# Norm and projection rows kept in their PSUM banks until the gate and the sum with X read them

**Trace summary.** How to read it: one execution, slowest core, us unless ns; L and a number is a source line. 1 busy time by engine, 2 the same in 40 slices (tenths; PEclk the granted TensorE clock), 3 DMA queues, 4 the chain that set the end, 5 groups by cost and what they waited for, 6 DMA issues and landing times.

```text
span 2408.6 us, 39351 instructions
## 1 busy us (share of the span) xinstructions
PE 1952.2 (81%) x12456; PEld 1169.6 (49%) x12456; DVE 1762.8 (73%) x4446; ACT 1609.7 (67%) x3141; POOL 1594.4 (66%) x1169
## 2 busy tenths in 40 slices
PE   2776788888898989888898989898988888766553
PEld 1333445554545555555545455555555554544333
DVE  2369797978788797979788878979797978664100
ACT  2455586877778686778777776878686877654320
POOL 0000166878777786878787777778687878777772
PEclk8899999999999999999999999999999999966565
DMA  3240526465656566474746565665748474545343
GB/s 119 77 121 22 137 56 140 94 154 115 143 113 151 118 140 141 102 181 94 180 99 140 112 153 109 152 131 125 156 92 191 92 159 90 100 86 102 68 78 73
DMA packets 353530, 283.49 MB, mean 118 GB/s; under 512 B 48064, under 2 KB 323248, under 8 KB 351024
## 3 DMA queue, kind: packets, MB, share of 16 engines
q1 hardware_dynamic: 251952, 200.69, 29.1%
q0 software_dynamic: 101376, 80.29, 24.0%
HBM read 121.46 MB, written 119.28 MB: 100 GB/s over the span
## 4 chain that ended last, share of the span: by engine, by line
PE 37%; ACT 27%; DVE 19%; issue 8%; POOL 5%; DMA 3%; SPq 2%; POOLq 0%; DVEq 0%; ACTq 0%
PE psum L1578 11%; PE psum L1603 5%; DVE hots L1452 4%; PE psum L1814 3%; ACT L1075 3%; ACT hots L1179 3%; PE psum L1815 3%; POOL acc_dram L1043 3%; ACT XT L1228 3%; PE psum L1796 2%; ACT L1221 2%; ACT PH L1221 2%; PE psum L1612 2%; PE psum L1710 2%; ACT PH L1215 2%
## 5 line engine op out<-in xcount | busy, mean ns | idle before, releaser
L1043 POOL DMA_INDIRECT acc_dram<-Y,IDA x512 | 839.4, 1639 | 192.4 <-issue 159.9
L1023 POOL DMA_INDIRECT G<-rows_dram,IDX x512 | 572.0, 1117 | 498.0 <-issue 412.6
L1452 DVE TENSOR_SCALAR_CACHE_REDUCE hots<-A,cand 96x384 f32<-96x384 f32 x720 | 400.8, 604 | 21.1 <-ACT A L1168 16.2
L1578 PE MATMUL psum<-SQ,m_all 128*128 128x384 f32 x576 | 216.5, 499 | 38.9 <-ACT SQ L1085 30.2
L1578 PE MATMUL psum<-U,m_all 128*128 128x384 f32 x576 | 219.9, 511 | 13.2 <-DVE U L1377 7.0
L1565 DVE TENSOR_TENSOR Y<-psum,GT 128x256 f32<-128x256 f32 x256 | 108.0, 422 | 154.4 <-PE psum L1805 135.0
L1796 PE MATMUL psum<-PH,w1s 128*128 128x288 f32 x512 | 193.1, 461 | 28.1 <-ACT PH L1215 12.8
L1190 ACT ACTIVATE PH<-psum 128x256 f32<-128x256 f32 x256 | 97.2, 380 | 131.8 <-PE psum L1790 130.5
L1085 ACT ACTIVATE SQ<-psum 128x768 f32<-128x768 f32 x144 | 115.4, 801 | 91.9 <-PE psum L1578 86.2
L1603 PE MATMUL psum<-stack,wconv 96*32 96x384 f32 x1536 | 157.2, 538 | 17.4 <-DMA stack<-XS 17.4
L1805 PE MATMUL psum<-w2s,PH 128*128 128x128 f32 x1024 | 169.3, 291 | 0.0
(11 more groups left out here) (205 smaller groups left out, 4780.1 us busy)
## 6 DMA issues: line engine op xcount, KB each, us to landing
stack<-XS SPq DMA_DIRECT2D x384, 100.0 KB
rows_dram<-XT SPq DMA_DIRECT2D x16, 1296.0 KB
X<-in_x SPq DMA_DIRECT2D x16, 1152.0 KB, 8.1
acc_dram<-zero_dram SPq DMA_DIRECT2D x16, 1152.0 KB
acc_dram<-XT SPq DMA_DIRECT2D x16, 1152.0 KB
FT<-acc_dram SPq DMA_DIRECT2D x96, 192.0 KB, 3.3
FB<-acc_dram SPq DMA_DIRECT2D x96, 192.0 KB, 4.0
out<-OT SPq DMA_DIRECT2D x96, 192.0 KB
```

The lines of the kernel that those rows point to most:

```text
L1023: nc.gpsimd.indirect_dma_start(G[e % NG][:, c, :], None, rows_dram[of], bass.IndirectOffsetOnAxis(IDX[of][:, col:col + 1], 0)).then_inc(ga ...
L1043: nc.gpsimd.indirect_dma_start(acc_dram[to], bass.IndirectOffsetOnAxis(IDA[of][:, col:col + 1], 0), Y[e % NY][:, c, :], None, compute_op=A ...
L1452: last = v.tensor_scalar((GT1, EQ1, P1)[i], A[:], cand[:, i + 1:i + 2].bitcast(F32), 0.0, ALU.is_ge, ALU.add, accum_out=cnt[:, i:i + 1])
L1578: last = mm(psum[:, 2 * ps + a, 0:CH], weights, src[:, at + a * CH:at + (a + 1) * CH], start=True, stop=True)
```

**Timings so far.**

| what | value |
|---|---|
| median of 3 runs | 2410.05 us (2408.77 to 2410.18) |
| the profiled execution's own time | 2410.48 us |
| its span in the profile | 2408.6 us |
| TensorE matmul busy | 1952.2 us, 81% |
| VectorE busy | 1762.8 us, 73% |
| ScalarE busy | 1609.7 us, 67% |
| GpSimd busy | 1594.4 us, 66% |
| chain that ended last | PE 37%, ACT 27%, DVE 19%, issue 8%, POOL 5% |
| 500 to 2000 us: PE, DVE busy of 1500 | 1326.99, 1244.55 us |

**Task.**

```python
        y = jnp.transpose(from_seq(y, k, H, W), (0, 2, 3, 1))
        y = layernorm(y, nw, nb)
        y = y * jax.nn.silu(z)
        return y @ Wout
    ...
        xm = jnp.concatenate(outs, -1) * skip_scale * xh
        xm = xm.reshape(B, H * W, C) * se[:, None, :]
        xm = layernorm(xm, norm_w, norm_b)
        xm = xm @ proj_w + proj_b
        return jnp.transpose(xm, (0, 2, 1)).reshape(B, C, H, W)
    ...
    x = x + _L0_conv_ref(_ln_c(x), ...)
    t = _to_tokens(x)
    t = t + _L0_ffn_ref(_ln_t(t), ...)
```

**Modification.**

`yn` writes its result back into the PSUM slot that it reads, and `g` reads it from there and writes the gated rows to CL. `pr` likewise writes back into its slot and `x2` reads it from there. TensorE's waits for a free slot change from `yn` to `g`. In the fixed order of a step, `g` of third 1 moves from behind `ranks` to right behind `yn` of third 1, and `g` of third 2 from behind `digits` to right behind `yn` of third 2; `g` of third 0 stays where it was.

```diff
--- before.py
+++ after.py
@@ -568,6 +568,7 @@
     scatter_mixed(1)
     m.var2(s, 2)
     m.yn(s, 1)
+    m.g(s, 1)
     rest(2)
     q.normalise(s, 2)
     raw(2)
@@ -581,19 +582,18 @@
     turned(9)
     q.ranks(s)
     turn(10)
-    m.g(s, 1)
     q.places(s)
     kp = q.bank7()
     q.places_turn(s, kp)
     f.sq1(nxt, 0)
     turned(10)
     m.yn(s, 2)
+    m.g(s, 2)
     f.var1(nxt, 0)
     f.rstd1(nxt, 0)
     q.digits(s, kp)
     f.cen1(nxt, other, 1)
     f.sq1(nxt, 1)
-    m.g(s, 2)
     kh0 = q.bank7()
     q.hot(s, 0, kh0)
     gather(13)
@@ -1353,13 +1353,13 @@
 
             def yn(self, s, t):
                 dve.wait_ge(S["rstd2"], done(s, t))
-                v.scalar_tensor_tensor(halves(CL[:, third(t)]), slot(psum, NORM2[t]), V["onorm_w"], halves(RS[t % 2][:]),
+                v.scalar_tensor_tensor(slot(psum, NORM2[t]), slot(psum, NORM2[t]), V["onorm_w"], halves(RS[t % 2][:]),
                                        ALU.mult, ALU.mult).then_inc(S["yn"], 1)
 
             def g(self, s, t):
                 dve.wait_ge(S["yn"], done(s, t))
                 dve.wait_ge(S["zs"], done(s, t))
-                v.scalar_tensor_tensor(CL[:, third(t)], CL[:, third(t)], V["onorm_b"], ZS[:, third(t)],
+                v.scalar_tensor_tensor(halves(CL[:, third(t)]), slot(psum, NORM2[t]), V["onorm_b"], halves(ZS[:, third(t)]),
                                        ALU.add, ALU.mult).then_inc(S["g"], 1)
 
             def xn(self, b, par, t):
@@ -1388,11 +1388,11 @@
             def pr(self, s, t):
                 dve.wait_ge(S["proj_pe"], done(s, t))
                 dve.wait_ge(S["rstd3"], done(s, t))
-                v.tensor_tensor(halves(CL[:, third(t)]), slot(psum, TAIL[t]), halves(RS[t % 2][:]), ALU.mult).then_inc(S["pr"], 1)
+                v.tensor_tensor(slot(psum, TAIL[t]), slot(psum, TAIL[t]), halves(RS[t % 2][:]), ALU.mult).then_inc(S["pr"], 1)
 
             def x2(self, s, par, t):
                 dve.wait_ge(S["pr"], done(s, t))
-                v.scalar_tensor_tensor(X[par][:, third(t)], CL[:, third(t)], proj_c, X[par][:, third(t)],
+                v.scalar_tensor_tensor(halves(X[par][:, third(t)]), slot(psum, TAIL[t]), proj_c, halves(X[par][:, third(t)]),
                                        ALU.add, ALU.add).then_inc(S["x2"], 1)
 
             def stats(self, s, t):
@@ -1641,7 +1641,7 @@
                 pe.wait_ge(S["hc"], done(s, t))
                 pe.wait_ge(S["u"], done(s, t))
                 if t == 2:
-                    pe.wait_ge(S["yn"], done(s, 0))
+                    pe.wait_ge(S["g"], done(s, 0))
                 for a in range(2):
                     cols, to = slice(t * TL + a * CH, t * TL + (a + 1) * CH), psum[:, 2 * NORM2[t] + a, 0:CH]
                     mm(to, M["CEN32"], DU[:, cols], start=True, stop=False)
@@ -1659,7 +1659,7 @@
             def cen1(self, b, par, t):
                 if t == 0:
                     wait(pe, x_loaded[par], (b + (2 - par)) * 8)
-                    wait(pe, S["yn"], b * TH - 1)
+                    wait(pe, S["g"], b * TH - 1)
                 elif t == 1:
                     wait(pe, S["ln2"], b * TH)
                 else:
@@ -1669,7 +1669,7 @@
             def var1(self, b, t):
                 pe.wait_ge(S["sq1"], done(b, t))
                 if t == 0:
-                    wait(pe, S["yn"], b * TH)
+                    wait(pe, S["g"], b * TH)
                 else:
                     wait(pe, S["ln1"], done(b, t - 1))
                 full(0, M["J128"], SQ[t % 2]).then_inc(S["var1_pe"], 1)
@@ -1679,9 +1679,9 @@
                 if t == 0:
                     wait(pe, *((S["ln2"], done(s)) if last_image else (S["xn"], both(s + 1, 1))))
                 elif t == 1:
-                    wait(pe, *((S["yn"], done(s)) if last_image else (S["ln1"], done(s + 1))))
+                    wait(pe, *((S["g"], done(s)) if last_image else (S["ln1"], done(s + 1))))
                 else:
-                    wait(pe, *((S["yn"], done(s)) if last_image else (S["xn"], both(s + 1))))
+                    wait(pe, *((S["g"], done(s)) if last_image else (S["xn"], both(s + 1))))
                 seq = CL[:].rearrange("p (h w) -> p h w", w=WW)
                 for a in range(2):
                     for k in range(KD):
```

**Predicted.** It took VectorE and TensorE both to have no slack. Shorter tails (1.9 and 1.3 us off) cancelled 3.2 us added by the moved gates, sum 0; leaning a little faster than 2410, it predicted 2409 us, range 2400 to 2418.

**Effect.** New time over old: 1.0057, so slower.

The changed kernel took 2426.85 us, median of 4 runs (2419.4 to 2429.3), against 2410.11 us (2408.77 to 2410.7): slower, ratio 1.0057, 95% interval 1.0044 to 1.0069. The ratio is the recorded one; the quotient of the two medians is 1.0069. The execution with the profile took 2419.4 us (span 2417.5 us), so its trace shows the quickest of the four and about half of the loss.

What follows compares the result with a forecast made beforehand.

Steps and rivals of the forecast that it cites:

- a small lean to faster: Whole kernel: 2409 us against 2410; chances 0.33 faster by over 0.2%, 0.47 within 0.2%, 0.20 slower by over 0.2%.
- keep the total work between the same neighbours: VectorE's two moved gates: ranks start about 1 us later and end at the same time, so no cost there.
- the two pairs of norm and gate: Each gate right behind its norm: step 0.93 us becomes about 1.03; 32 pairs times 0.10 us add 3.2 us.
- The offset that did not come: VectorE's PSUM writes: tails 40 ns shorter, 1.9 us off at 48 sums and 1.3 us off at the moved gates.
- The banks' longer hold: TensorE's first norm matmul starts at 873.04, the moved gate would end near 871.6, so the hold costs little.
- The way to slower that it named: VectorE's 96 in-place PSUM writes each 0.3 us longer, about half on the path: 2424 us; any slowing over 0.2% 0.20.

**Why the prediction was wrong.**

It forecast 2409 us, 2400 to 2418, with a small lean to faster. Measured were 2426.9 us, ratio 1.0057 (1.0044 to 1.0069). The main cause is the move of the two gates: they had covered VectorE's waits for its own results, and moved they don't. With these moves alone, everything else as before, the kernel took 2428.7 us against 2410.2; with the projection part alone 2410.7. Lost overlap costs time without any move too: four added waits of VectorE for its own results an image, in the old order, took 2416.7 us against 2410.7, a third of what the moves cost.

**The step that failed** was that the moved gates "keep the total work between the same neighbours", so that the ranks would start a microsecond later and end at the same time. The work is the same but the steps are not. Before, one gate stood between the scan of the ranks and the product that waits for it, the other between the digits and the one-hot product that waits for them. An instruction that waits for nothing of its predecessor starts 0.93 us behind the start of a 1.02 us instruction, one that waits for it 1.04 to 1.07 us behind. The ranks did start a microsecond later, but the product behind them started 4.55 us after the norm of third 1 instead of 4.28. The prediction priced this for the two pairs of norm and gate (0.10 us each, measured 0.11 to 0.14), but not for the two gaps that the gates left behind, which cost another 0.11 and 0.24 us. VectorE's stretch from the norm of third 1 to the first one-hot product grew from 8.69 to 9.31 us, 0.62 us an image, where the prediction had 0.2 us an image (3.2 us in all) and set it off to 0. With one gate moved alone the stretch was 8.95 us, with the other alone 9.10 us, and each kernel lost 6 to 7 us. No run loosened the two waits, which ask for one step more than the data do (the product behind the ranks reads the first of two scans, the one-hot product the first of two sets of digits).

**The offset that did not come**: it took 3.2 us off for writes to PSUM that would be 40 ns shorter. They are 7 and 8 ns longer (norm 1014 to 1021 ns, projection 958 to 966 ns), and the sum with X steps 1.00 us behind its product as before.

**What was not in the sum** is TensorE's clock. How often it fell to 1.2 GHz changed too: one or two falls of 3.4 us an image before, two in nearly every image after, and each adds about 1.6 us (130.6 against 132.2 us in the kernel before). In the profiled executions the fourth image's norm of third 1 starts within about 0.1 us of the same time in both kernels, and the last image's at 2068.2 us instead of 2053.1. Over these twelve images the longer stretch makes 7.4 us of the 15, and four more falls (22 against 18) about 6.4. Some 6 us come back in the last steps, where the mean clock was 0.67 instead of 0.64, so over the whole span the clock was no lower than before (0.925 against 0.922), and this execution lost 8.9 us. The other three executions of the changed kernel took 2425.8 to 2429.3 us at 0.918 to 0.922; no trace shows how their longer time divides. Kernels with nearly the same stretch differ by the number of falls: with both gates moved and only the norm of third 2 through SBUF the kernel took 2415.4 us, and four of its mid-run images in a row had no fall. Why is open.

**The banks' longer hold** was said to cost little, from the first norm's centring product. That holds for this product in the changed kernel; with the gates in their old places it idles 0.85 us for the gate. The prediction overlooked the variance product behind it, which overwrites the slot of third 2: TensorE now idles 1.55 us for the gate there, 24.3 us in 15 images. With the moves made and all results in SBUF that idle time showed no price: the longer waits left the time at 2428.4 against 2428.7 us. Whether it has one in the changed kernel is open, since the norm of third 2 through SBUF, which takes the wait away, gave the 2415.4 us. It has a large one in the old order: with the hold but the gates in their old places TensorE idles for both gates, the clock falls more often, and the kernel took 2452.5 us. So the hold needs the moves, and the moves bring it from 42 us of loss to 17, at a cost of their own. The prediction treated the two as separate small terms.

**The way to slower that it named**, in-place writes 0.3 us longer and 2424 us, came near the measured time by luck, as the writes are 7 to 8 ns longer and not 300.

The Trainium skill, page "VectorE: DVE Perf Modes", section on the DRAIN, reports eight chained copies that took 13.88 us with a semaphore after each and with one at the end alike. The rows here differ: 0.93 us from start to start without a wait between two instructions, 1.05 us with one, and some 6 us over the whole kernel for four such waits added to every image. The measurement decides for this case.

**What to carry to other kernels.**

Before moving an instruction next to its producer, look at what stands on either side of it: if its right neighbour waits for its left one, it is filling a gap, and the move pays at both ends. Look also whether that wait asks for more than the data do. Keeping a result in its bank shifts the bank's release from the producer to the last reader, so every product that overwrites the bank has to be checked, not the first alone. Where the granted clock falls at one place in some rounds of a loop and not in others, compare the rounds at the same number of falls, and expect a small real loss to come out multiplied or nearly hidden in the median.

**What the runs showed of the hardware that was not expected.**

- VectorE wrote 768 elements of 4 bytes a partition back into the PSUM banks that it read in 1021 and 966 ns, 7 to 8 ns longer than to SBUF (1014 and 958 ns). Writes to other banks than those read were not run.
- A wait of VectorE for its own last result costs about 0.12 us at these sizes (1.05 against 0.93 us from start to start), and 0.24 to 0.39 us behind the short instruction ahead of the one-hot product (0.46 and 0.61 us against 0.22; the short instruction is itself recorded 0.36 and 0.50 us long there, against 0.29).
- TensorE's clock fell to 1.2 GHz for 3.4 us at the same place of the program in one image and not in the next, behind the same 1.52 us of idle time; the twelve products there took 1.60 or 0.92 us.
